# Window attention: value-weighting matmuls over pairs of heads as full 128-column tiles, with the row sums inverted and applied per half of the partitions

## The diff under test

In place of 24 matmuls for each window, with a stationary operand of 64 columns (one block of one head in each set) and 18 moving columns, alternately for the lower and the upper half of the output partitions, there are 12 with a stationary operand of 128 columns (two blocks) and 36 moving columns. Each half of the output partitions now finds its own values in 18 of the 36 columns, and products of one block with the other's values in the rest, which nobody reads. So VectorE takes the reciprocal and the product in two operations each, one for each half of the partitions, each of as many elements in the free dimension as before.

```diff
-            recip = tile(ctx, "recip", [P, 24], F32)
+            recip = tile(ctx, "recip", [P, 12, 2], F32)
...
                     for pair in range(4):
-                        at = ((w % 3) * 4 + pair) * 2 * VC
-                        terms = ((p_hi, v_hi), (p_hi, v_lo), (p_lo, v_hi))
-                        for i, (stat, mov) in enumerate(terms):
-                            for par in range(2):
-                                h = 2 * pair + par
-                                mm = pe.matmul(ps_o[g][PIX * par:PIX * par + PIX, at:at + 2 * VC],
-                                               stat[slot][:, h * PIX:(h + 1) * PIX],
-                                               mov[k][:, w, h * 2 * VC:(h + 1) * 2 * VC], start=(i == 0), stop=(i == 2))
+                        two = slice(pair * P, (pair + 1) * P)
+                        out = ps_o[g][:, (w % 3) * 4 * VG + pair * VG:(w % 3) * 4 * VG + (pair + 1) * VG]
+                        v = slice(pair * VG, (pair + 1) * VG)
+                        pe.matmul(out, p_hi[slot][:, two], v_hi[k][:, w, v], start=True, stop=False)
+                        pe.matmul(out, p_hi[slot][:, two], v_lo[k][:, w, v], start=False, stop=False)
+                        mm = pe.matmul(out, p_lo[slot][:, two], v_hi[k][:, w, v], start=False, stop=True)
                     mm.then_inc(s_av, 1)
...
-                    dve.reciprocal(recip[:], ap(ps_o[g], 512, 0, P, DH, [[VC, 24]])).then_inc(s_rec, 1)
+                    for par in range(2):
+                        sums = ap(ps_o[g], 512, PIX * par, PIX, par * 2 * VC + DH, [[VG, 12], [VC, 2]])
+                        last = dve.reciprocal(recip[PIX * par:PIX * par + PIX], sums)
+                    last.then_inc(s_rec, 1)
                     dve.wait_ge(s_rec, 2 * u + g + 1)
-                    dve.tensor_tensor(o_n[g][:].rearrange("p w (n d) -> p (w n) d", d=DH),
-                                      ap(ps_o[g], 512, 0, P, 0, [[VC, 24], [1, DH]]),
-                                      recip[:].unsqueeze(2).to_broadcast([P, 24, DH]), ALU.mult).then_inc(s_norm, 1)
+                    for par in range(2):
+                        hp = slice(PIX * par, PIX * par + PIX)
+                        vals = ap(ps_o[g], 512, PIX * par, PIX, par * 2 * VC, [[VG, 12], [VC, 2], [1, DH]])
+                        dst = o_n[g][hp].rearrange("p w (r h d) -> p (w r) h d", r=4, h=2)
+                        last = dve.tensor_tensor(dst, vals, recip[hp].unsqueeze(3).to_broadcast([PIX, 12, 2, DH]),
+                                                 ALU.mult)
+                    last.then_inc(s_norm, 1)
```

## What the kernel has to compute

```python
dots = jnp.einsum('wnid,wnjd->wnij', q, k) * scale
attn = jax.nn.softmax(dots + bias[None], axis=-1)
out = jnp.einsum('wnij,wnjd->wnid', attn, v)      # 576 windows of 64 pixels, 16 heads, 8 channels
```

## The kernel as it stood

| what | value |
|---|---|
| median time of 3 runs | 2914.09 us |
| the profiled execution, its own time | 2915.34 us |
| its span | 2913.5 us |
| PE busy, 36631 matmuls | 2606.8 us, 89% |
| PEld busy, 36631 loads | 1598.8 us, 55% |
| DVE busy | 1980.6 us, 68% |
| ACT busy | 1582.1 us, 54% |
| POOL busy | 950.5 us, 33% |
| reciprocal of the sums, L1011, 128x24 | 298 ns each |
| operand of the row maxima, L1002, 48x512, two in each unit | 679 ns each |

### Its profile

One profiled execution on the slowest core, in us unless ns is written; L12 is line 12 of the kernel. 1 busy time (PEld: TensorE's weight loads), 2 busy tenths in 40 slices (PEclk: granted clock), 3 DMA queues, 4 the chain that ended last, 5 costly groups with the idle time before them and its releaser, 6 DMA issues. The chain is left out here.

```text
span 2913.5 us, 88767 instructions
## 1 busy us (share of the span) xinstructions
PE 2606.8 (89%) x36631; PEld 1598.8 (55%) x36631; DVE 1980.6 (68%) x3330; ACT 1582.1 (54%) x2916; POOL 950.5 (33%) x890
## 2 busy tenths in 40 slices
PE   1039999999999999999999999959999966999999
PEld 1015666666666666666666666634444433555555
DVE  5746766677667666676676667769999947556441
ACT  3525666666666666666666666645555534344331
POOL 2014444444444444444444444432322221000000
PEclk9999999999999999999999999979999986999999
DMA  7843444444444444444444444476777743343411
GB/s 243 294 140 94 112 110 110 109 109 109 110 114 113 117 119 110 109 109 110 113 114 110 110 108 109 109 164 168 184 174 182 177 143 131 103 131 95 139 44 47
DMA packets 288482, 371.24 MB, mean 127 GB/s; under 512 B 177888, under 2 KB 254624, under 8 KB 287072
## 3 DMA queue, kind: packets, MB, share of 16 engines
q1 hardware_dynamic: 283152, 362.25, 47.3%
q10 hardware_dynamic: 4560, 2.48, 0.4%
q0 software_dynamic: 384, 1.00, 0.1%
HBM read 140.88 MB, written 100.59 MB: 83 GB/s over the span
## 5 line engine op out<-in xcount | busy, mean ns | idle before, releaser
L924 POOL TENSOR_TENSOR p_lo<-p,p_hi 128x512 f16<-128x512 f32 x576 | 679.3, 1179 | 950.6 <-ACT p_hi L871 710.1
L870 ACT ACTIVATE p<-ps 128x512 f32<-128x512 f32 x576 | 343.9, 597 | 134.1 <-PE ps L756 131.5
L991 DVE TENSOR_REDUCE mx<-ps 128x8 f32<-128x512 f32 x582 | 392.5, 689 | 16.9 <-PE ps L725 7.8
L871 ACT ACTIVATE p_hi<-ps 128x512 f16<-128x512 f32 x576 | 341.0, 592 | 0.0
L971 DVE TENSOR_TENSOR v_lo<-ps_p,v_hi 64x192 f16<-64x192 f32 x392 | 146.5, 374 | 258.0 <-ACT v_hi L860 253.0
L668 PE MATMUL ps_l<-slab_hi,wl_hi 128*128 128x384 f16 x882 | 301.6, 342 | 0.0
L1475 PE MATMUL ps_c<-z_hi,w_hi 128*128 128x384 f16 (+1 forms) x864 | 282.8, 327 | 11.6 <-DVE z_lo L1667 11.6
L670 PE MATMUL ps_l<-slab_hi,wl_lo 128*128 128x384 f16 x882 | 292.9, 332 | 0.0
L669 PE MATMUL ps_l<-slab_lo,wl_hi 128*128 128x384 f16 x882 | 292.9, 332 | 0.0
L1477 PE MATMUL ps_c<-z_hi,w_lo 128*128 128x384 f16 (+1 forms) x864 | 282.3, 327 | 0.0
L1476 PE MATMUL ps_c<-z_lo,w_hi 128*128 128x384 f16 (+1 forms) x864 | 282.2, 327 | 0.0
(11 more groups left out here) (182 smaller groups left out, 5737.9 us busy)
## 6 DMA issues: line engine op xcount, KB each, us to landing
qblk<-qblk SPq DMA_DIRECT2D x194, 384.0 KB, 5.2
kz_hi<-k_hi SPq DMA_DIRECT2D x194, 96.0 KB, 2.6
xb<-in_x SPq DMA_DIRECT2D x4, 4608.0 KB, 15.1
local_d<-loc SPq DMA_DIRECT2D x48, 384.0 KB, 5.5
attn_d<-o_t SPq DMA_DIRECT2D x48, 384.0 KB, 4.8
o_in<-attn_d SPq DMA_DIRECT2D x128, 144.0 KB, 4.1
l_in<-local_d SPq DMA_DIRECT2D x128, 144.0 KB, 3.9
taps<-in_bands SPq DMA_DIRECT2D x32, 576.0 KB, 5.4
```

Of the source, the lines that this page charges most:

```text
L870: act.activation(p32[w % SLOTS][:], ps_2[w % 2][:], ACT.Exp)
L871: act.activation(p_hi[w % SLOTS][:], ps_2[w % 2][:], ACT.Exp).then_inc(s_exp, 1)
L924: pool.tensor_tensor(p_lo[w % SLOTS][:], p32[w % SLOTS][:], p_hi[w % SLOTS][:], ALU.subtract).then_inc(s_plo, 1)
L991: dve.tensor_reduce(mx[:, w * HALF:(w + 1) * HALF], ps_1[w % 2][:].rearrange("p (h j) -> p h j", h=HALF), AX.X, ALU.max).then_inc(s_max, 1)
```

## Forecast, written ahead of the run

The prediction took TensorE to bound the attention stage, with some slack on VectorE. From 2914 us it subtracted 76 us for the weighing's pace and added 16 us for VectorE's delay: 2854 us, range 2808 to 2905 us.

## On the chip

Faster: a run takes 1.5% less time than it did.

The changed kernel takes 2868.79 us (median), against 2914.02 us for the kernel before, measured beside it. The ratio is 0.9846, with a 95% interval of 0.983 to 0.9862: faster by 1.5%, 45 us. Of its four executions three lie between 2867.72 and 2869.17 us; the fourth was a slow one of 4841.48 us, of unknown cause, and the ratio leaves it out.

What follows compares the result with a forecast made beforehand.

Steps and rivals of the forecast that it cites:

- TensorE bounds the stage: Attention stage: TensorE busy for 397 of 400 us at the full clock, so the weighing's cost goes into the time directly.
- The loads of 64 weight columns set the pace before, and a full-width load is quicker: Weighing: 64-column loads, not moving columns, make pairs start 31 ns apart; a full load stays 98 ns against 112.
- A pace of 20 ns, 76 us saved: Weighing: one full-width matmul per pair, load hidden behind 15 ns of streaming, saves 11 ns times 6912; limits 104 us and nothing.
- Switches between tile shapes keep their number: Attention stage, TensorE: the switch behind the weighing only moves ahead of it, so no time was counted for it.
- VectorE's additional work mostly fits its slack, 16 us given back: Normalising: 125 us more VectorE work, mostly in slack; delaying the row maxima's operand, for which next scores wait, costs 16 us.
- The strongest way to a slower kernel: Weighing: a 128-column load takes twice a 64-column one, unhidden, 62 ns for 31: 214 us more, 3128 us; slower had chance 0.13.

## Looking back

### Why the kernel became faster, and what the prediction had right and wrong

The change made the kernel 45 us faster (2914 to 2869 us; 2854 us was predicted, with a range of 2808 to 2905) because TensorE, which bounds the attention stage, does the weighing of the values at a quicker pace and changes the shape of its tiles less often. Two thirds of the gain are pace: 31.7 ns for a pair of 64-column tiles became 25.05 ns for one full-width matmul, which took 62 ns from the stretch between the first and the last start in each of 576 windows (349 to 287 ns), 36 us. One third is two changes between 64-column and full-width tiles fewer in each of 96 units, 18 us by the starts in the trace. A wait that TensorE now meets earlier gave 6 us back. That makes 48 us in the attention stage. The profiled executions differ by 47.6 us and the medians by 45, because the profiled one was 1.3 us slower than the median before and 1.1 us faster than it after.

That the forecast came within 15 us of the measured time is partly luck: it had 40 us too much for the pace, which stood against 18 us for the changes of shape that it left out and 10 us that it gave back too much.

- **TensorE bounds the stage: right.** It was busy for 397 us of 400 before and for 396 after.
- **The loads of 64 weight columns set the pace before, and a full-width load is quicker: right.** The prediction had it from the records of the loads alone (112 ns for 64 columns, 98 for 128). With 96 weight columns in the place of 128 a matmul started every 45.0 ns, with 64 columns in one half of the array alone every 31.7 ns, against 25.05 ns with 128. The Trainium skill says in "TensorEngine Tiling (Array Packing)", Restrictions, that column tiling disables the fast weight load, and in "TensorE: Matmul & The Clock Gate", Weight-path perf modes, that it is on when the number of weights is 128 and the type isn't FP32. By that rule 96 columns have to be slower than 128, and the trace agrees: 45.0 against 25.05 ns.
- **A pace of 20 ns, 76 us saved: the term that was mis-sized.** The reasoning was that 15 ns of streaming and some overhead would be all that is left. With full-width loads and 18 moving columns in place of 36 the pace stayed at 25.04 ns; with 72 it was 32.6. So up to 36 moving columns neither load nor streaming sets the pace, and the saving was 36 us. What does set the 25 ns was not taken apart. The Trainium skill has this floor in "TensorE: Matmul & The Clock Gate", Back-to-back issue gap: about 60 cycles, 25 ns, for 1 to 64 moving columns. The trace agrees, with 25.04 ns for 18 columns and 25.05 ns for 36.
- **"Switches between tile shapes keep their number": the step that failed.** It held for five of the six steps of a unit. In the sixth the weighing stands between the transposition of the row maxima and the convolution. The transposition's stationary operand has 48 columns and so looks narrow, but it follows 64-column work only after 316 ns, where other 64-column work comes after 218. By these gaps it is full-width work in between 64-column work, and it cost two changes of shape that the change took away. With the transposition alone moved behind the weighing in the kernel before, so that it adjoins the convolution, that kernel took 2891.65 us in place of 2913.33: 21.7 us, 226 ns a unit, 113 ns a change. The same move in the changed kernel left the period of a unit as it was (17.158 and 17.156 us). That the shape costs the gap, and not the narrow load, was seen with other stationary operands in the changed kernel: the convolution started 117 ns behind 64-column tiles, but 45 ns, one pace, behind tiles with 96 weight columns. The Trainium skill says in "TensorEngine Tiling (Array Packing)", Key Properties, that changing the tiling mode drains TensorE, which fits these gaps.
- **VectorE's additional work mostly fits its slack, 16 us given back: right in kind, and the 16 us weren't there.** Half the partitions cost as much as all (355 and 358 ns for the product), so the work did double. With VectorE's two operations put into the kernel before alone, the time stayed the same (2914.07 for 2913.33 us) and the period of a unit too (17.660 for 17.658 us), so the wait for the operand of the row maxima, where the 16 us were to arise, didn't grow; with one operation each in the changed kernel it took 2864.8 us in place of 2868.8, of which the units account for 1 us.
- **What was given back instead** is a wait that was there before. Timelines of all engines, of the kernel before and then of the kernel after, from the projection of the values (first L690) to the last scores of a unit (L748):

```profile
1013.59 0.22 PE L690 MATMUL ps_p<-wv_hi,yw_hi 128*64 128x64 f16 x2
...
1014.87 0.76 DVE L971 TENSOR_TENSOR v_lo<-ps_p,v_hi 64x192 f16<-64x192 f32 x2 [2.44 <-ACT v_hi L860]
1015.67 0.69 DVE L991 TENSOR_REDUCE mx<-ps 128x8 f32<-128x512 f32 x1
...
1016.41 0.41 PE L748 MATMUL ps<-shift,pick 128*64 128x512 f16 x2
```

```profile
1006.96 0.22 PE L690 MATMUL ps_p<-wv_hi,yw_hi 128*64 128x64 f16 x2
...
1008.25 0.76 DVE L969 TENSOR_TENSOR v_lo<-ps_p,v_hi 64x192 f16<-64x192 f32 x2 [2.01 <-ACT v_hi L858]
1009.03 0.69 DVE L989 TENSOR_REDUCE mx<-ps 128x8 f32<-128x512 f32 x1
...
1009.78 0.41 PE L748 MATMUL ps<-shift,pick 128*64 128x512 f16 x2 [0.17 <-DVE mx L989]
```

The last scores wait for the last row maximum, which VectorE takes behind the remainders of the values (v_lo), which wait for ScalarE and the projection. From the first start of L690 to L748 it is 2.82 us in both kernels: that stretch is bound by the chain of three engines and not by TensorE, and what TensorE saved in the weighing in it came back as a longer wait, 58 ns a unit, 6 us. The changed kernel with 96 weight columns in half of the windows shows it from the other side. Its timeline of PE, between the same two points:

```profile
1014.15 0.22 PE L690 MATMUL ps_p<-wv_hi,yw_hi 128*64 128x64 f16 x2
...
1016.97 0.41 PE L748 MATMUL ps<-shift,pick 128*64 128x512 f16 x2
```

The weighing in this stretch was slower there, so that TensorE reached its second projection of the values (L690) 2.43 us behind the first, where it was 2.24 us in the kernel before and 2.18 us in the changed one. From the last start of that projection to the scores it then took 120 ns, where it was 306 and 365 ns, and the whole is 2.82 us again. No run shortened the chain itself.

The strongest way to a slower kernel, a full-width load twice as long as a narrow one and not hidden (3128 us), is excluded by the paces with 18, 36 and 72 moving columns.

### What to carry to other kernels

Count the changes of tile shape on TensorE, not only its matmuls: put full-width work next to full-width work, and find out from the gaps in the starts which kind an instruction is, since a transposition in 32 bits counted as full-width here at 48 columns. For many small matmuls compare the loads before the streaming: a full 128-column stationary operand was loaded more quickly than 96 or 64 columns, and under it neither fewer moving columns nor a narrower tile brought anything below 25 ns. When the engine that bounds a stage becomes faster, look for the stretches between its waits whose length is set by a chain of other engines: they keep their length, and that share of the gain is lost.

### What the runs showed of the hardware that was not expected

- The pace of small matmuls in f16 at the full clock: 25.05 ns with 128 weight columns and 36 moving ones, 25.04 with 18, 32.6 with 72; 45.0 ns with 96 weight columns; 31.7 ns with 64, for a lone tile as for a pair of tiles in both halves of the array.
- A change between 64-column and full-width tiles cost TensorE 113 ns, by two changes that went with one moved instruction (226 ns a unit, 21.7 us in all).
- VectorE took 355 ns for 64x192 elements and 358 ns for 128x192, 300 ns for 64x24 and 298 for 128x24.
